# The last stage of a two-layer transformer tower: its loop written out, its gathers reading their offsets from the table of places

## The chip, the cores and the metric

The kernel runs on one core of one Trainium2 chip. The metric is the device time of one execution in microseconds, as the median of several runs.

## The reference

The reference is a small tower: a token mixer, two attention blocks and two feed-forward blocks over 16 x 256 = 4096 tokens of 512 channels, with a layer norm after each block. The change concerns only the end of the last block, a mixture of 8 experts of which each token uses 2. Cut to that:

```python
probs = jax.nn.softmax(logits, axis=-1)
topv, topi = jax.lax.top_k(probs, K)                      # K = 2
topv = topv / jnp.sum(topv, axis=-1, keepdims=True)
w_dense = jnp.zeros((t, e), ht.dtype).at[jnp.arange(t)[:, None], topi].set(topv)
...
moe = jnp.einsum('te,ted->td', w_dense, eo)               # two experts' outputs, weighted
sh = jax.nn.silu(ht @ sw_gate) * (ht @ sw_up) @ sw_down
return (moe + sh).reshape(b, s, d)
...
h = _layernorm(h + _L1_ffn_ref(h, ...), axis=-1)          # (x - m) / sqrt(v + eps)
```

## The kernel before

The kernel is written engine by engine, with every wait put in by hand. Its stages follow each other with a barrier of all engines between them: token mixer and first attention, first feed-forward and second attention, the experts, and last `combine`, the only function that the diff touches.

When `combine` starts, three tables lie in the on-chip memory. `res` (`e_res` in the trace) holds for each of the 4096 tokens the residual plus the shared expert's output, as 32 token tiles of 128 tokens by 512 channels. `place` (`e_place`, 128 x 2 x 32, uint32) holds for each token the row numbers of its two expert outputs in `ys`, a scratch tensor in device memory. `share` holds the two weights. The experts have written `ys` before.

`combine` takes the 32 tiles in half-groups of 4; two half-groups (`half` 0 and 1) make a group of `NB` = 8 tiles with a set of buffers each, so that one half-group is gathered while the other is computed. Each engine runs a function `body(i, half, more)` for the half-groups in turn; a helper `groups` calls it, in a hardware loop (`Fori`) over the first three groups and written out for the last.

- POOL (GpSimd) gathers. `gather(t, b)` copies the two columns of `place` for tile `t` into a small tile `pl[b]` (`f_pl`, 128 x 2; L2297), waits for the copy, and issues two indirect DMAs (L2301), each of which fetches 128 rows of 2 KB from `ys` into `g[b][0]` or `g[b][1]` (`f_g`). Ahead of the loop it gathers all 8 tiles of the first group. In `body` it waits until DVE has used up the buffers of this half-group, gathers the half-group's next four tiles, then raises the half-group's variances to the power -0.5 (L2311) and multiplies them with the negated means (the product `nmr`, `f_nmr`, L2313).
- DVE waits for the eight gathers of a half-group, adds weight x first row to `res` (first additions, L2328, four instructions), waits for the store that last read these rows of `o`, adds weight x second row (second additions, L2334, into `o`, `f_o`), and takes mean and variance (L2338 to L2345).
- ScalarE waits for the product and normalises the four tiles in place (L2354).
- SP stores the four tiles to `out` (L2366), 1 MB at a time.

So POOL's order of work within a half-group is: 4 x (copy, gather, gather) for the half-group after next, then power and product for the present one. The expert stage has a form close to the changed one: L2066 issues 64 indirect scatters written out, each with an offset column of `addr` (`e_addr`, 128 x 2 x 32) itself.

Of the kernel before, what the change touches and what calls it, by code (L numbers as in the profile page):

```python
# [13 lines left out]
P = 128  # L14
# [38 lines left out]
def carry_wait(eng, passed):  # L53


    eng.sem_inc(passed, 1)  # L56
# [1586 lines left out]
TT = T // P  # L1643
# [12 lines left out]
def experts(nc, w_in, rms_in, router_in, tri_in, small_in, tok_in, ident_in, h3, token_list, ys, out):  # L1656

    with ExitStack() as octx:
        om = Memory(nc, octx)
        res = om.sb("e_res", [P, TT, D])
        place = om.sb("e_place", [P, 2, TT], mybir.dt.uint32)
        share = om.sb("e_share", [P, 2, TT])
        with ExitStack() as ctx:
            expert_items(nc, Memory(nc, ctx), res, place, share, w_in, rms_in, router_in, tri_in, small_in, tok_in,
                         ident_in, h3, token_list, ys)
        with ExitStack() as ctx:  # L1670
            combine(nc, Memory(nc, ctx), res, place, share, ys, out)
# [584 lines left out]
def combine(nc, m, res, place, share, ys, out):  # L2256


    GROUP = 4
    NB = 2 * GROUP  # L2260
    g = [[m.sb(f"f_g{k}{n}", [P, D]) for k in range(2)] for n in range(NB)]
    pl = [m.sb(f"f_pl{n}", [P, 2], mybir.dt.uint32) for n in range(NB)]
    st = m.sb("f_st", [P, NB, 6])
    mv = m.sb("f_mv", [P, NB, 2])
    nhalf = m.sb("f_nhalf", [P, GROUP])
    nmr = m.sb("f_nmr", [P, NB])
    o = m.sb("f_o", [P, NB, D])

    copied = m.sem("f_copied")
    dve_passed = m.sem("f_dve_passed")  # L2270
    pool_passed = m.sem("f_pool_passed")
    landed = [m.sem(f"f_landed{n}") for n in range(2)]
    chain = m.sem("f_chain")
    var = m.sem("f_var")
    rstd = m.sem("f_rstd")
    shift = m.sem("f_shift")
    normed = m.sem("f_normed")
    stored = [m.sem(f"f_stored{n}") for n in range(2)]
    rows = ys.rearrange("s p r d -> (s p r) d")
    out_v = out.rearrange("b (t p) d -> p (b t) d", p=P)  # L2280
    block = m.ctx.enter_context(nc.Block())

    def groups(eng, body):

        with eng.Fori(0, TT // NB - 1) as i:  # L2285
            body(i, 0, True)
            body(i, 1, True)
        body(TT // NB - 1, 0, False)
        body(TT // NB - 1, 1, False)

    @block.gpsimd
    def _(pool):
        pool.memset(nhalf[:, :], -0.5).then_inc(copied, 1)
        pool.wait_ge(copied, 1)

        def gather(t, b):
            pool.tensor_copy(pl[b][:, :], place[:, :, bass.ds(t, 1)].rearrange("p k o -> p (k o)")).then_inc(copied, 1)  # L2297
            pool.wait_ge(copied, t + 2)  # L2298
            carry_wait(pool, pool_passed)
            for k in range(2):  # L2300
                pool.indirect_dma_start(g[b][k][:, :], None, rows, bass.IndirectOffsetOnAxis(pl[b][:, k:k + 1], 0))\  # L2301
                    .then_inc(landed[b // GROUP], 16)

        def body(i, half, more):
            if more:
                pool.wait_ge(chain, i * 8 + (half * 4 + 2))
                for b in range(half * GROUP, (half + 1) * GROUP):
                    gather(i * NB + (NB + b), b)
            m_, v_ = [mv[:, half * GROUP:(half + 1) * GROUP, k] for k in range(2)]
            pool.wait_ge(var, i * 2 + (half + 1))  # L2310
            pool.tensor_tensor(v_, v_, nhalf[:, :], ALU.pow).then_inc(rstd, 1)  # L2311
            pool.wait_ge(rstd, i * 2 + (half + 1))
            pool.tensor_tensor(nmr[:, half * GROUP:(half + 1) * GROUP], m_, v_, ALU.mult).then_inc(shift, 1)  # L2313

        for b in range(NB):
            gather(b, b)
        groups(pool, body)

    @block.vector
    def _(dve):  # L2320
        def body(i, half, more):
            c = Chain(dve, chain, i * 8 + half * 4)
            bufs = range(half * GROUP, (half + 1) * GROUP)
            group = slice(half * GROUP, (half + 1) * GROUP)
            dve.wait_ge(landed[half], i * (GROUP * 32) + GROUP * 32)
            for b in bufs:
                t = i * NB + b
                ins = dve.scalar_tensor_tensor(g[b][0][:, :], g[b][0][:, :], share[:, 0, bass.ds(t, 1)],  # L2328
                                               res[:, bass.ds(t, 1), :].rearrange("p o d -> p (o d)"), ALU.mult,
                                               ALU.add)  # L2330
            c(ins)
            dve.wait_ge(stored[half], i * 16 + 1)
            for b in bufs:
                ins = dve.scalar_tensor_tensor(o[:, b, :], g[b][1][:, :], share[:, 1, bass.ds(i * NB + b, 1)],  # L2334
                                               g[b][0][:, :], ALU.mult, ALU.add)
            c(ins)
            for b in bufs:
                ins = dve.bn_stats(st[:, b, :], o[:, b, :])  # L2338
            c(ins)
            carry_wait(dve, dve_passed)  # L2340
            for b in bufs:
                ins = dve.bn_aggr(mv[:, b, :], st[:, b, :])  # L2342
            c(ins)
            dve.tensor_scalar(mv[:, group, 0], mv[:, group, 0], -1.0, None, ALU.mult)  # L2344
            dve.tensor_scalar(mv[:, group, 1], mv[:, group, 1], LN_EPS, None, ALU.add).then_inc(var, 1)  # L2345

        groups(dve, body)

    @block.scalar
    def _(act):  # L2350
        def body(i, half, more):
            act.wait_ge(shift, i * 2 + (half + 1))
            for b in range(half * GROUP, (half + 1) * GROUP):
                act.activation(o[:, b, :], o[:, b, :], ACT.Identity, bias=nmr[:, b:b + 1], scale=mv[:, b, 1:2])\  # L2354
                   .then_inc(normed, 1)

        groups(act, body)

    @block.sync
    def _(sp):  # L2360
        for half in range(2):
            sp.sem_inc(stored[half], 1)

        def body(i, half, more):
            sp.wait_ge(normed, i * NB + (half + 1) * GROUP)
            sp.dma_start(out_v[:, bass.ds(i * NB + half * GROUP, GROUP), :], o[:, half * GROUP:(half + 1) * GROUP, :])\  # L2366
              .then_inc(stored[half], 16)

        groups(sp, body)
        for half in range(2):  # L2370
            sp.wait_ge(stored[half], 16 * (TT // NB) + 1)
# [114 lines left out]
```

## Time and profile before

| | |
|---|---|
| median of 3 runs | 3578.44 us (3575.04 to 3580.21) |
| the profiled execution | 3572.54 us |
| its span in the trace | 3570.5 us |
| granted TensorE clock, mean share | 0.951 |
| the last stage, `combine` | from 3427.8 us to the span's end |
| instructions in the trace | 58942 |

The span runs from the first to the last instruction of the trace; the profiled execution's time is a little longer than it. All rows below come from this one execution. Times within the trace are counted from the start of the span.

### The profile page before, as it was taken

Reading aid. Unit: us, or ns where it says so; the run is one execution under the profiler, and the core shown is the slowest. Engines: PE = TensorE matmul, PEld = TensorE weight load, DVE = VectorE, ACT = ScalarE, POOL = GpSimd, SP = SyncE. Lnnn points to the kernel's source line nnn. Section 1 sums busy time; section 2 is a strip of 40 time slices with the busy share of each in tenths; the row PEclk is TensorE's granted clock in tenths of the full one; section 3 lists DMA queues with packets and bytes.
Section 4 is the critical chain, followed back from the end, with each engine's and each line's share of the span. In section 5 each row is a group of like instructions: output and inputs, shape, how many; then the busy total and the mean of one; then the engine's idle time right before and its main releaser. Section 6 shows DMA issues by size and latency. Waiting matters only on the chain. (4 is left out here: it accounts for less than half of the span.)

```text
span 3570.5 us, 58942 instructions
## 1 busy us (share of the span) xinstructions
PE 2948.6 (83%) x18910; PEld 2546.8 (71%) x18926; DVE 2584.9 (72%) x6815; ACT 1577.0 (44%) x4548; POOL 959.7 (27%) x1195
## 2 busy tenths in 40 slices
PE   4767999999999999999769888898855898898830
PEld 4767888888888888888657777777733777777720
DVE  9976777777777777777667788778746556666635
ACT  5533444444444444444345666656643234444412
POOL 0002333333333333333222222222212512222145
PEclk9999999999999999999979999999967999999965
DMA  2221000000000000000100000000031024444445
GB/s 84 80 84 38 19 18 18 18 10 14 14 18 18 18 18 18 18 18 18 57 13 25 13 25 25 25 25 13 19 108 40 1 64 172 164 164 172 157 131 186
DMA packets 121378, 190.81 MB, mean 53 GB/s; under 512 B 74865, under 2 KB 77554, under 8 KB 115090
## 3 DMA queue, kind: packets, MB, share of 16 engines
q1 hardware_dynamic: 106642, 147.96, 12.5%
q0 software_dynamic: 14592, 41.04, 4.2%
q8 instruction: 77, 1.26, 0.1%
q14 instruction: 67, 0.55, 0.0%
HBM read 131.22 MB, written 57.75 MB: 53 GB/s over the span
## 5 line engine op out<-in xcount | busy, mean ns | idle before, releaser
L835 POOL TENSOR_TENSOR turn<-turn 128x256 f32<-128x256 f32 x272 | 200.9, 738 | 795.2 <-DVE turn L900 795.2
L430 PE MATMUL proj<-xTh,wqh 128*128 128x256 f32 x1024 | 298.0, 291 | 0.0
L432 PE MATMUL proj<-xTh,wql 128*128 128x256 f32 x1024 | 289.3, 283 | 0.0
L431 PE MATMUL proj<-xTl,wqh 128*128 128x256 f32 x1024 | 289.3, 282 | 0.0
L990 DVE TENSOR_SCALAR prob<-prob,inv 128x128 f32<-128x128 f32 (+1 forms) x512 | 254.2, 536 | 9.1
L430 PE MATMUL acc<-woh,oTh 128*128 128x512 f32 x512 | 226.3, 442 | 41.6 <-DVE oTl L980 37.4
L797 ACT ACTIVATE oTh<-oTp 128x256 fp32r<-128x256 f32 x256 | 98.4, 384 | 346.1 <-PE oTp L432 346.1
L971 DVE CUSTOM_DVE_ANT_0 prob<-sc,mask 128x128 f32<-128x128 f32 (+1 forms) x512 | 161.9, 353 | 121.5 <-PE sc L432 120.1
L1421 ACT ACTIVATE b_prob<-b_prob,b_mx 128x128 f32<-128x128 f32 (+1 forms) x512 | 227.1, 447 | 34.1 <-DVE b_mx L1599 32.7
L802 ACT ACTIVATE prob<-prob,mx 128x128 f32<-128x128 f32 (+1 forms) x512 | 226.8, 446 | 27.5 <-DVE mx L971 27.5
L840 POOL TENSOR_TENSOR ql<-turn,qh 128x256 fp32r<-128x256 f32 x240 | 177.1, 738 | 133.7 <-ACT qh L773 133.7
L420 PE MATMUL kps<-vv,s 128*128 128x64 f32 x512 | 136.2, 422 | 87.6 <-DVE s L296 46.1
L432 PE MATMUL acc<-woh,oTl 128*128 128x512 f32 x512 | 201.5, 394 | 0.0
L431 PE MATMUL acc<-wol,oTh 128*128 128x512 f32 x512 | 200.9, 392 | 0.0
L431 PEld LDWEIGHTS proj<-xTl,wqh 128*128 128x128 f32 x1024 | 195.7, 191 | 0.6
L430 PEld LDWEIGHTS proj<-xTh,wqh 128*128 128x128 f32 x1024 | 195.3, 191 | 0.6
L432 PEld LDWEIGHTS proj<-xTh,wql 128*128 128x128 f32 x1024 | 195.2, 191 | 0.0
L430 PE MATMUL e_gu<-e_xTh,e_wh 128*128 128x512 f32 x496 | 193.2, 389 | 1.6 <-DVE e_xTl L2210 1.6
L431 PE MATMUL e_gu<-e_xTl,e_wh 128*128 128x512 f32 x496 | 193.0, 389 | 0.0
L432 PE MATMUL e_gu<-e_xTh,e_wl 128*128 128x512 f32 x496 | 193.0, 389 | 0.0
L1350 PE MATMUL b_oTp<-b_pTh,b_vh 128*128 128x256 f32 (+1 forms) x512 | 155.8, 304 | 43.4 <-DVE b_pTl L1606 42.8
L420 PEld LDWEIGHTS kps<-vv,s 128*128 128x128 f32 x512 | 123.9, 332 | 89.6 <-issue 89.6
(375 smaller groups left out, 9936.7 us busy)
## 6 DMA issues: line engine op xcount, KB each, us to landing
e_wraw<-in_wexp SPq DMA_DIRECT2D x24, 1536.0 KB, 6.6
ys<-e_yb SPq DMA_DIRECT2D x23, 1024.0 KB, 5.3
h<-kout SPq DMA_DIRECT2D x16, 512.0 KB, 4.0
xs<-h SPq DMA_DIRECT2D x32, 256.0 KB, 3.2
res<-h SPq DMA_DIRECT2D x32, 256.0 KB, 3.8
h<-res SPq DMA_DIRECT2D x16, 512.0 KB, 2.8
b_x<-h SPq DMA_DIRECT2D x16, 512.0 KB, 4.0
h<-b_y SPq DMA_DIRECT2D x16, 512.0 KB, 3.1
```

The costliest lines, as they stand in the source:

```text
L420: mm = pe.matmul(kps[chunk % 4][:, h, :], s1[chunk % S_BUFS][:, h], vv[n % 2][:, j * HC + h, :], start=True, stop=one)
L430: pe.matmul(out, lhs[0], rhs[0], start=start, stop=False)
L431: pe.matmul(out, lhs[0], rhs[1], start=False, stop=False)
L432: return pe.matmul(out, lhs[1], rhs[0], start=False, stop=stop)
L797: act.activation(oT[0][:, :], oTp[:, 0:S], ACT.Copy).then_inc(ot_hi, 1)
L802: ins = act.activation(prob[h % 2][:, a:b], prob[h % 2][:, a:b], ACT.Exp, bias=mx[:, h % 2, t:t + 1], scale=-1.0, accum_out=sums[:, h % 2, ...
L835: pool.tensor_tensor(a, a, b, ALU.add).then_inc(rope_sum, 1)
L840: pool.tensor_tensor(lo, products(r)[0], hi.bitcast(F32), ALU.subtract).then_inc(rope_lo, 1)
L971: ins = dve.tensor_tensor_reduce(out=prob[h % 2][:, a:b], in0=sc[:, a:b], in1=mask[:, 2 * P - (b - a):2 * P], scale=-SCALE, scalar=BIG, op ...
L990: ins = dve.tensor_scalar(prob[h % 2][:, a:b], prob[h % 2][:, a:b], inv[:, h % 2, t:t + 1], None, ALU.mult)
L1350: mm = pe.matmul(o[:, first:S], v[seg.parity][a][:, t, cols], p[b][:, keys], start=r == 0 and t == 0 and n == 0, stop=r == 3 and t == 1 an ...
L1421: ins = act.activation(prob[s % 4][:, a:b], prob[s % 4][:, a:b], ACT.Exp, bias=mx[:, s % 4, t:t + 1], scale=-1.0, accum_out=sums[:, seg.pa ...
```

## The change

The helper `groups` becomes a plain Python loop, so that each engine's eight half-groups stand one after the other in its program, with waits on constants. `gather` loses the copy, the wait on it and a register count that a loop needs; the indirect DMAs take their offset column straight from `place`. The small tiles `pl` go. The wait for the memset of `nhalf` moves from POOL's start to behind the first 16 gathers.

```diff
     def groups(eng, body):
-        with eng.Fori(0, TT // NB - 1) as i:
-            body(i, 0, True)
-            body(i, 1, True)
-        body(TT // NB - 1, 0, False)
-        body(TT // NB - 1, 1, False)
+        for i in range(TT // NB):
+            for half in range(2):
+                body(i, half, i < TT // NB - 1)
 
     @block.gpsimd
     def _(pool):
-        pool.memset(nhalf[:, :], -0.5).then_inc(copied, 1)
-        pool.wait_ge(copied, 1)
+        pool.memset(nhalf[:, :], -0.5).then_inc(nhalf_set, 1)
 
         def gather(t, b):
-            pool.tensor_copy(pl[b][:, :], place[:, :, bass.ds(t, 1)].rearrange("p k o -> p (k o)")).then_inc(copied, 1)
-            pool.wait_ge(copied, t + 2)
-            carry_wait(pool, pool_passed)
             for k in range(2):
-                pool.indirect_dma_start(g[b][k][:, :], None, rows, bass.IndirectOffsetOnAxis(pl[b][:, k:k + 1], 0))\
+                pool.indirect_dma_start(g[b][k][:, :], None, rows, bass.IndirectOffsetOnAxis(place[:, k, t:t + 1], 0))\
                     .then_inc(landed[b // GROUP], 16)
...
         for b in range(NB):
             gather(b, b)
+        pool.wait_ge(nhalf_set, 1)
         groups(pool, body)
```

POOL at the start of the stage, before: the memset and the first two tiles of the eight (each row gives line, operation, output and inputs, and the semaphores waited for).

```order
L2293 MEMSET f_nhalf 128x4
L2297 COPY f_pl0<-e_place 128x2 [waits f_copied]
L2301 DMA f_g00<-ys,f_pl0 128x512 [waits f_copied]
L2301 DMA f_g10<-ys,f_pl0 128x512
L2297 COPY f_pl1<-e_place 128x2
L2301 DMA f_g01<-ys,f_pl1 128x512 [waits f_copied]
L2301 DMA f_g11<-ys,f_pl1 128x512
```

POOL at the same place in the change, up to the second half-group; the row of 16 gathers is the first group.

```order
L2289 MEMSET f_nhalf 128x4
L2293 DMA f_g<-ys,e_place 128x512 x16
L2293 DMA f_g<-ys,e_place 128x512 [waits f_chain,f_nhalf_set]
L2293 DMA f_g<-ys,e_place 128x512 x7
L2303 TENSOR_TENSOR f_mv<-f_mv,f_nhalf 128x4 [waits f_var]
L2305 TENSOR_TENSOR f_nmr<-f_mv 128x4 [waits f_rstd]
```

Where copy and pair of gathers alternated, the gathers now follow each other, and the wait for the memset stands at the seventeenth gather, together with the wait for DVE.

POOL in the loop, before: from the product of half 0 into the first two tiles of half 1.

```order
L2313 TENSOR_TENSOR f_nmr<-f_mv 128x4 [waits f_rstd]
L2306 REGISTER_ALU
L2297 ISA [waits f_chain]
L2297 COPY f_pl<-e_place 128x2
L2298 REGISTER_ALU
L2301 DMA f_g<-ys,f_pl 128x512 [waits f_copied]
L2301 DMA f_g<-ys,f_pl 128x512
L2297 ISA
L2297 COPY f_pl<-e_place 128x2
L2298 REGISTER_ALU
L2301 DMA f_g<-ys,f_pl 128x512 [waits f_copied]
L2301 DMA f_g<-ys,f_pl 128x512
```

POOL at the same place in the change: from a product to the next.

```order
L2305 TENSOR_TENSOR f_nmr<-f_mv 128x4 [waits f_rstd]
L2293 DMA f_g<-ys,e_place 128x512 [waits f_chain]
L2293 DMA f_g<-ys,e_place 128x512 x7
L2303 TENSOR_TENSOR f_mv<-f_mv,f_nhalf 128x4 [waits f_var]
L2305 TENSOR_TENSOR f_nmr<-f_mv 128x4 [waits f_rstd]
```

The wait for DVE (`f_chain`) moves from the first copy to the first gather, and of each tile's copy, register instruction and wait nothing is left. The order of gathers, power and product is the same.

## Rows read from the trace of the kernel before

**Rows 1.** The page's first part: busy us (share of the span) xinstructions, by engine.
```profile
PE 2948.6 (83%) x18910; PEld 2546.8 (71%) x18926; DVE 2584.9 (72%) x6815; ACT 1577.0 (44%) x4548; POOL 959.7 (27%) x1195
```

**Rows 2.** Chain that ended last, 3415 to 3571 us: shares by line.
```profile
by line: issue 35.5%; POOL f_g L2301 29.8%; POOL f_pl L2297 6.8%; POOL f_mv L2311 4.7%; ACT f_o L2354 2.9%; DMA out<-f_o 2.8%; DVE f_o L2334 1.8%; DVE f_st L2338 1.6%; POOLq L2298 0.5%; ACTq L1670 0.5%; POOL f_nmr L2313 0.4%; POOLq L56 0.3%
```

**Rows 3.** POOL in order of time, stage's start: start, duration, [idle before <-releaser].
```profile
3427.83 0.10 POOL L2293 MEMSET f_nhalf<- 128x4 f32 x1 [50.94 <-POOLq L1667]
3428.00 0.18 POOL L2297 COPY f_pl<-e_place 128x2 uint32<-128x2 uint32 x1
3429.02 1.06 POOL L2301 DMA_INDIRECT f_g<-ys,f_pl  x1 [0.83 <-POOL f_pl L2297]
3430.38 0.96 POOL L2301 DMA_INDIRECT f_g<-ys,f_pl  x1 [0.30 <-issue]
3431.35 0.19 POOL L2297 COPY f_pl<-e_place 128x2 uint32<-128x2 uint32 x1
...
3434.58 0.19 POOL L2297 COPY f_pl<-e_place 128x2 uint32<-128x2 uint32 x1
```

**Rows 4.** POOL in order of time, middle of the last stage.
```profile
3470.35 0.20 POOL L2313 TENSOR_TENSOR f_nmr<-f_mv 128x4 f32<-128x4 f32 x1
...
3501.29 0.20 POOL L2313 TENSOR_TENSOR f_nmr<-f_mv 128x4 f32<-128x4 f32 x1
3501.45 0.18 POOL L2297 COPY f_pl<-e_place 128x2 uint32 x1
3502.46 1.03 POOL L2301 DMA_INDIRECT f_g<-ys,f_pl  x1 [0.82 <-POOL f_pl L2297]
3503.80 1.33 POOL L2301 DMA_INDIRECT f_g<-ys,f_pl  x1 [0.30 <-issue]
3505.13 0.53 POOL L2297 COPY f_pl<-e_place 128x2 uint32 x1
...
3510.97 0.95 POOL L2301 DMA_INDIRECT f_g<-ys,f_pl  x1 [0.31 <-issue]
...
3515.45 1.05 POOL L2311 TENSOR_TENSOR f_mv<-f_mv,f_nhalf 128x4 f32<-128x4 f32 x1
3516.57 0.20 POOL L2313 TENSOR_TENSOR f_nmr<-f_mv 128x4 f32<-128x4 f32 x1
...
3547.69 0.20 POOL L2313 TENSOR_TENSOR f_nmr<-f_mv 128x4 f32<-128x4 f32 x1
```

**Rows 5.** DVE in order of time, its first (L2328) and second (L2334) additions.
```profile
3502.88 2.74 DVE L2328 SCALAR_TENSOR_TENSOR f_g<-f_g,e_share,e_res 128x512 f32<-128x512 f32 x4 [1.83 <-DMA f_g<-ys,f_pl]
3510.24 2.78 DVE L2334 SCALAR_TENSOR_TENSOR f_o<-f_g,e_share 128x512 f32<-128x512 f32 x4 [4.62 <-DMA out<-f_o]
...
3526.30 2.74 DVE L2334 SCALAR_TENSOR_TENSOR f_o<-f_g,e_share 128x512 f32<-128x512 f32 x4 [5.53 <-DMA out<-f_o]
...
3555.43 2.74 DVE L2334 SCALAR_TENSOR_TENSOR f_o<-f_g,e_share 128x512 f32<-128x512 f32 x4 [3.56 <-DMA out<-f_o]
```

**Rows 6.** POOL in order of time, the 64 scatters of the routing.
```profile
2748.35 4.09 POOL L2066 DMA_INDIRECT token_list<-e_tok,e_addr  x1 [41.25 <-DVE e_owner L2203]
...
2755.24 0.96 POOL L2066 DMA_INDIRECT token_list<-e_tok,e_addr  x1 [0.30 <-issue]
...
2834.34 0.95 POOL L2066 DMA_INDIRECT token_list<-e_tok,e_addr  x1 [0.30 <-issue]
```

**Rows 7.** POOL grouped by line: count | busy us, mean ns | idle before.
```profile
L2297 POOL COPY f_pl<-e_place 128x2 uint32 (+1 forms) x32 | 10.4, 326 | 0.7 <-issue 0.5
```

**Rows 8.** Who waited for whom, 3425 to 3571: us in total, times, longest.
```profile
POOL f_g L2301 <- POOL f_pl L2297: 26.0, 32, 0.8
```

**Rows 9.** The stores of L2366, from issue to landing.
```profile
DMA to landing us min/median/max: 4.3/5.6/6.2
```

**Rows 10.** DMA queues, 3425 to 3571: packets, MB, share of 16 engines' time.
```profile
q0 software_dynamic: 5120, 16.78, 39.1%
q1 hardware_dynamic: 4336, 9.18, 17.0%
```

More of the change, by code:

```diff
@@ L2261, in combine @@
     g = [[m.sb(f"f_g{k}{n}", [P, D]) for k in range(2)] for n in range(NB)]
-    pl = [m.sb(f"f_pl{n}", [P, 2], mybir.dt.uint32) for n in range(NB)]
     st = m.sb("f_st", [P, NB, 6])
@@ L2267, in combine @@
     o = m.sb("f_o", [P, NB, D])
-    copied = m.sem("f_copied")
+    nhalf_set = m.sem("f_nhalf_set")
     dve_passed = m.sem("f_dve_passed")
-    pool_passed = m.sem("f_pool_passed")
     landed = [m.sem(f"f_landed{n}") for n in range(2)]
```

## The prediction

> **What bounds the kernel now.** The page's first part says that PE is busy 83% of the span and POOL 27% [rows 1], but the change touches only the last stage, where PE does nothing, so the shares of the whole span say nothing about it. I therefore read the chain that ended last, cut to the stretch from 3415 us on [rows 2]. It names two things: "issue" (35.5%) and POOL's own lines, L2301 (the gathers) with 29.8%, L2297 (the copies) with 6.8% and L2311 (the power) with 4.7%. "issue" is time in which the engine waits for nothing that the profile shows. So the last stage hangs on POOL and on the gaps between its own instructions.
>
> Next I read POOL's instructions in order of time. At the start of the stage [rows 3] a tile of tokens takes a copy (0.18 us), 0.83 us until the first gather starts, the gather, 0.30 us, the second gather, and at once the next copy: from copy to copy 3.35 us for the first tile and 3.23 us for the second (3431.35 to 3434.58). In the middle of the stage [rows 4] POOL goes copy, gather, gather four times, then power and product (1.05 + 0.08 + 0.20 us), and begins again 0.16 us after the product started. The product of the first half-group starts at 3470.35 and that of the sixth at 3547.69, so the period is 77.34 / 5 = 15.47 us per half-group. POOL never waits for another engine in between.
>
> DVE's second addition (L2334) waits for the store of two half-groups before; it starts at 3510.24 [rows 5], 4.6 us after its first addition ended, yet POOL asks for its result only at about 3517, so this wait costs nothing today. It is the next candidate, though.
>
> **The change, part by part.**
>
> *Copies removed.* 32 copies took 10.4 us [rows 7], and the gathers behind them stood 26.0 us idle [rows 8]. Such a gap does not vanish: a gather behind a gather still stands 0.30 us [rows 3]. That bounds the gain on POOL at 10.4 + 26.0 - 32 x 0.30 = 26.8 us.
>
> *Gathers that read the big table.* The trace has the same form elsewhere: the 64 scatters of L2066 take their offsets from columns of `e_addr`, which has the shape of `e_place` (2 x 32 per partition), and run without a copy. From the third at 2755.24 to the last at 2834.34 they are 61 steps in 79.10 us, 1.297 us each including some disturbed ones; an undisturbed step is 0.96 + 0.30 = 1.26 us [rows 6]. I take 1.26 and price disturbance by itself. Bounds: below, the 0.95 + 0.30 = 1.25 us of a present gather [rows 3]; above, 1.36 us, the step of scatters if the slow first one (4.09 us) and its successor are spread over all 64.
>
> *Start of the stage.* The first gather starts at 3429.02. Without the copy it stands behind the memset at 3427.83 by a gap of the kind of 0.8 us, so at about 3428.6: 0.4 us gained. The wait on the memset moves behind 16 gathers and is met by then.
>
> *Between product and next gather.* Today the gather starts 1.17 us after the product's start (3501.29 to 3502.46) [rows 4]. Without the copy it is at least 0.20 + 0.30 = 0.50 us and at most 0.20 + 0.83 = 1.03 us; I take 0.8, nearer to the upper row, since this gather too sits behind an instruction that is no gather.
>
> *Disturbance by DVE.* DVE's additions run in bursts of 2.74 us, two per half-group [rows 5]. Beside them a copy took 0.53 instead of 0.18 us and one gather 1.33 instead of 0.96, but another gather (3510.97, inside the burst that began at 3510.24) took 0.95 [rows 4]. Undisturbed, today's period would be 1.17 us up to the first gather, 3.23 - 1.00 = 2.23 for the first tile's gathers, 3 x 3.23 for the other tiles, 0.02, and 1.12 from power to product: 14.23 us. So disturbance and loop together cost 1.24 us of the 15.47. The gathers' share in the period shown is 0.07 + 0.37 = 0.44 us (1.03 and 1.33 over 0.96), the rest are copies. Without copies more gathers fall into bursts: bounds 0.44 and 1.24, I take 0.8, between them, since a gather is shown both hit and spared. A rule speaks against the change here: the Trainium skill, "SBUF — State Buffer", section "Who interferes with whom", says that DVE and GpSimd share one port pair as an exclusive lock, for DVE instructions with two SBUF inputs against a GpSimd instruction that reads SBUF. By that rule gathers, as readers of offsets, would stand still for whole bursts (rival 5); the copy of 0.53 us agrees with it, the gather of 0.95 us inside a burst doesn't.
>
> *Sum on POOL.* Period: 0.8 + (8 x 1.26 - 0.30 = 9.78) + 0.02 + 1.12 + 0.8 = 12.52 us, against 15.47. First product: 3428.6 + (24 x 1.26 - 0.30 = 29.94) + 1.6 (two half-groups of disturbance) + 0.02 + 1.12 = 3461.3, against 3470.35: 9.0 us earlier. Five periods give 5 x 2.95 = 14.7 us more. Together 23.7 us at the sixth product. What follows it (today 3547.69 to the span's end at 3570.5: ScalarE, the sixth store, the last additions at 3555.43 [rows 5], the norm, the last store) holds neither copies nor gathers and keeps its 22.8 us; the seventh half-group's norm lies inside it as it does now.
>
> *Does the next wait take over?* From a product's start to the end of the addition that waits for its store: from 3501.29 to 3510.24 it is 8.95 us until DVE starts, from 3516.57 to 3526.30 it is 9.73 us [rows 4, 5], and the burst takes 2.74 us: 11.7 to 12.5, I take 12.0 us. POOL wants that result after the next product: 12.52 + 0.8 = 13.3 us. With 0.1 to 0.8 us for the gather to see it, the slack is 0.5 to 1.2 us with 12.0, and gone with 12.5. It holds if a store takes little longer. The stores land 4.3 to 6.2 us after issue [rows 9], the 4.3 with no gathers beside it. If the excess over 4.3 grows with the rate of gathers (15.47 / 12.52 = 1.24), 0.3 to 0.4 us is added: just hidden.
>
> *Loops written out.* SP, ScalarE and DVE lose register and branch instructions. These engines are waited for by nobody in the middle of the stage, so I cost this at nothing; were that cover gone, it would shorten the 8.95 us between a product and DVE's start, of which these instructions are a part that I don't price: they are only removed, so it can't be a loss. On POOL they are in the 1.24 us above. The stages before are the same instructions.
>
> Profiled execution: 3572.5 - 23.7 = 3548.8 us. The median of the three runs shown lies 5.9 us above that execution, so for such runs 3578.4 - 23.7 = 3554.7 us.
>
> **Rivals.** A change of under 0.2% (7 us) can't be told from none.
>
> 1. *The store becomes the bound.* The 16 engines need 2.84 us for a store (17.0% of 146 us for 9.18 MB) and 0.89 us for a gather (39.1% of 146 us for 64) [rows 10]: 8 x 0.89 + 2.84 = 9.96 us per half-group, less than 12.5, so the engines as a whole don't bind. But a store that shares them evenly with waiting gathers takes 2 x 2.84 + (4.3 - 2.84) = 7.1 us, one more than now. The loop over two half-groups is then 12.0 + 1.0 + (0.1 to 0.8) + 11.7 (block of gathers, power, disturbance) = 24.8 to 25.5 us, a period of 12.4 to 12.8: still the sum, give or take 1.5 us. Only with a third share, 3 x 2.84 + 1.46 = 10.0 us, does it bind: 28.4 / 2 = 14.2 us, 9.0 + 5 x 1.27 = 15 us gained, 3563 us. For it speaks that DVE already waits for stores; against it, that they land within 6.2 us at today's rate.
> 2. *POOL is freer than I price it:* gap 0.5, disturbance 0.45, period 11.9, held at about 12.1 by the store: 9.5 + 5 x 3.4 = 26.5 us, 3552 us.
> 3. *The other side: reading the big table costs per gather what the copy cost.* If the 0.83 us gap is the price of a fresh offset rather than of a gather behind a copy, every gather has it: step 0.96 + 0.83 = 1.79, block 8 x 1.79 - 0.83 = 13.5, period 16.2, first product 3.1 us later, in all 3.1 + 5 x 0.75 = 7 us slower, 3585 us. It decides from a step of 1.26 + 23.7 / 64 = 1.63 us on. The scatters' 1.26 us from a table of that shape speaks clearly against it.
> 4. *Straight code has to be fetched,* the price perhaps that of the first scatter (4.09 - 0.96 = 3.1 us). To eat 23.7 us it would have to occur eight times on POOL; 64 scatters written out show it once, at their start. Two or three of them: 14 to 17 us gained, 3563 us.
> 5. *Gathers are locked out for whole bursts.* Then a period is 11.72 + 2 x 2.74 = 17.2 us, 5 x 1.7 us more than today, and the start of the stage gives nothing back: 9 us slower, 3587 us. The same lock would make today's period 14.23 + 5.48 = 19.7 us, and it is 15.47.
>
> **How the numbers follow.** The sum as it stands (19 to 26 us gained) 0.74; rival 1 with the third share 0.08 and rival 4 in its mild form 0.05 (13 to 19 us gained); rival 2, 0.06; about nothing, with a step between 1.5 and 1.7 us or rival 3 at its 7 us, 0.04; rival 5, or 3 and 4 in a harder form, slower, 0.03. So faster 0.93, same 0.04, slower 0.03. For the range I take the ends of the unknown costs, 26.5 us from the fastest run shown (3575.0) and 17 us (a step of 1.36 us: 64 x 0.10 less) from the slowest (3580.2): 3548 to 3563.
>
> **What would show it.** POOL: no L2297 copies, gathers 1.26 us apart, the product's period 12 to 13 us, the first product at about 3461. DVE's wait for `out<-f_o` should grow or stay, and the gather after a product start within 0.8 us of it. I am wrong if gathers show gaps above 0.30 us inside a block of eight, if the first gather of a block regularly waits for DVE's second addition (rival 1), or if the time from the sixth product to the end is no longer 22.8 us.

## The result and the profile after

| | before | after |
|---|---|---|
| median | 3578.44 us (5 runs, 3575.04 to 3588.61) | 3554.74 us (5 runs, 3551.07 to 3557.74) |
| ratio after / before | | 0.9928, 95% interval 0.9911 to 0.9945 |
| span of the profiled execution | 3570.5 us | 3549.0 us |
| last stage, from POOL's memset to the span's end | 142.67 us | 116.64 us |
| first product after the memset | 42.52 us | 33.11 us |
| period from product to product (first to sixth) | 15.47 us | 12.17 us |
| sixth product to the span's end | 22.81 us | 22.66 us |

The change made the kernel faster by 23.7 us of the median; by the ratio's interval, 20 to 32 us. Within the profiled executions the last stage lost 26.03 us: 9.41 up to the first product, 16.5 in five periods, 0.15 behind the sixth product. The spans differ by less, 21.5 us, because the changed execution reached its last stage 4.53 us later. The code ahead of that stage is the same. Seven further profiles (the changed kernel and the experiments below) have their first gather anywhere from 3426.1 to 3434.4 us, against 3429.0 before, so a shift of this size needs no cause in the change. Where a difference is a few microseconds, I therefore read the length of the stage and not the total.

The chain that ended last, cut to the last stage, answers to [rows 2]. The copies have left it, the gathers' share has gone from 29.8% to 48.3% (of a shorter stretch), and "issue" from 35.5% to 15.2%:

```profile
by line: POOL f_g L2293 48.3%; issue 15.2%; POOL f_mv L2303 6.8%; ACT f_o L2347 3.8%; DMA out<-f_o 3.2%; DVE f_o L2327 2.1%; DVE f_st L2331 1.9%; POOL f_nmr L2305 1.0%; ACTq L1670 0.5%; DVE f_mv L2335 0.3%; POOLq L1670 0.2%; DVE f_mv L2337 
```

POOL in order of time answers to [rows 3] and [rows 4]: the start of the stage, the first product, and places in the middle (start, duration, and in brackets the idle time before and what ended it).

```profile
3432.36 0.10 POOL L2289 MEMSET f_nhalf<- 128x4 f32 x1 [48.32 <-POOLq L1667]
3433.06 1.05 POOL L2293 DMA_INDIRECT f_g<-ys,e_place  x1 [0.60 <-issue]
3434.42 0.97 POOL L2293 DMA_INDIRECT f_g<-ys,e_place  x1 [0.30 <-issue]
...
3465.47 0.20 POOL L2305 TENSOR_TENSOR f_nmr<-f_mv 128x4 f32<-128x4 f32 x1
3465.82 1.01 POOL L2293 DMA_INDIRECT f_g<-ys,e_place  x1 [0.15 <-issue]
...
3487.85 1.52 POOL L2303 TENSOR_TENSOR f_mv<-f_mv,f_nhalf 128x4 f32<-128x4 f32 x1
3489.45 0.40 POOL L2305 TENSOR_TENSOR f_nmr<-f_mv 128x4 f32<-128x4 f32 x1
3490.08 1.01 POOL L2293 DMA_INDIRECT f_g<-ys,e_place  x1 [0.23 <-DVE f_o L2327]
...
3502.32 0.20 POOL L2305 TENSOR_TENSOR f_nmr<-f_mv 128x4 f32<-128x4 f32 x1
3502.67 1.01 POOL L2293 DMA_INDIRECT f_g<-ys,e_place  x1 [0.15 <-issue]
...
3511.57 1.39 POOL L2293 DMA_INDIRECT f_g<-ys,e_place  x1 [0.30 <-issue]
3512.98 1.38 POOL L2303 TENSOR_TENSOR f_mv<-f_mv,f_nhalf 128x4 f32<-128x4 f32 x1
...
3526.34 0.20 POOL L2305 TENSOR_TENSOR f_nmr<-f_mv 128x4 f32<-128x4 f32 x1
```

There are three things to see. Gathers follow each other at 3434.42 - 3433.06 = 1.36 us at first and 1.26 us where undisturbed, with 0.30 us between them. Between a product and the next gather there is 0.15 us idle: 0.35 us from start to start (3465.47 to 3465.82, 3502.32 to 3502.67), once 0.63 us (3489.45 to 3490.08), where the product took 0.40 us and POOL waited 0.23 us for DVE's second addition. And the power instruction, 1.05 us before in [rows 4], now takes 1.52 and 1.38 us.

DVE in order of time answers to [rows 5]:

```profile
3487.06 2.74 DVE L2327 SCALAR_TENSOR_TENSOR f_o<-f_g,e_share 128x512 f32<-128x512 f32 x4 [4.38 <-DMA out<-f_o]
...
3498.60 2.74 DVE L2327 SCALAR_TENSOR_TENSOR f_o<-f_g,e_share 128x512 f32<-128x512 f32 x4 [2.85 <-DMA out<-f_o]
...
3511.37 2.74 DVE L2327 SCALAR_TENSOR_TENSOR f_o<-f_g,e_share 128x512 f32<-128x512 f32 x4 [4.07 <-DMA out<-f_o]
...
3523.28 2.74 DVE L2327 SCALAR_TENSOR_TENSOR f_o<-f_g,e_share 128x512 f32<-128x512 f32 x4 [3.21 <-DMA out<-f_o]
...
3529.23 2.73 DVE L2321 SCALAR_TENSOR_TENSOR f_g<-f_g,e_share,e_res 128x512 f32<-128x512 f32 x4
3533.86 2.74 DVE L2327 SCALAR_TENSOR_TENSOR f_o<-f_g,e_share 128x512 f32<-128x512 f32 x4 [1.90 <-DMA out<-f_o]
```

The second additions (L2327) wait for a store as before, 2.85 to 4.38 us in the middle of the stage. They now run just where POOL wants to compute its power: the burst of 3487.06 to 3489.80 covers the power of 3487.85. The stores themselves land as before in [rows 9]:

```profile
DMA to landing us min/median/max: 4.2/5.4/6.1
```

POOL's instructions grouped by line (count, busy us and mean ns, idle before):

```profile
L2293 POOL DMA_INDIRECT f_g<-ys,e_place x64 | 64.9, 1014 | 19.1 <-issue 18.9 <-DVE f_o L2327 0.2
...
L2303 POOL TENSOR_TENSOR f_mv<-f_mv,f_nhalf 128x4 f32<-128x4 f32 x8 | 10.5, 1318 | 11.6 <-DVE f_mv L2338 11.5
```

The 64 gathers took 64.9 us; 64 x 0.955 us would be 61.1. Eight powers took 10.5 us; 8 x 1.05 would be 8.4.

### The profile page after: what moved, and what is told of

It reads as the page before. It is cut to its first block and busy times, and to the rows that moved or that the text cites. A ratio compares the mean times of both kernels' runs of the same rounds, so it can differ in the third digit from the quotient of the medians.

```text
span 3549.0 us, 58710 instructions
## 1 busy us (share of the span) xinstructions
PE 2951.6 (83%) x18910; PEld 2549.5 (72%) x18926; DVE 2584.6 (73%) x6815; ACT 1577.2 (44%) x4548; POOL 950.5 (27%) x1163
```

## The experiments

Every stage length below counts from POOL's memset to the span's end unless it says otherwise, and every one is from one profiled execution. The diffs of experiments 2 to 6 are shortened; experiments 3 to 6 also lay out the small tiles and `o` as separate tiles, one for each set, and leave out a semaphore instruction on DVE ahead of the means and variances.

**1. Loops written out, copies kept.** The kernel before, with one part of the change alone:

```diff
     def groups(eng, body):
-        with eng.Fori(0, TT // NB - 1) as i:
-            body(i, 0, True)
-            body(i, 1, True)
-        body(TT // NB - 1, 0, False)
-        body(TT // NB - 1, 1, False)
+        for i in range(TT // NB):
+            for half in range(2):
+                body(i, half, i < TT // NB - 1)
```

> This is the kernel before with one half of the change: the loops are written out for all tiles, the copies and the waits on them stay. The last stage (from POOL's memset of f_nhalf to the span's end) took 142.7 us before and 116.6 us after, a period from product to product 15.47 and 12.17 us. Theory A (the gain is the copies and the idle time of the gathers behind them; the loop cost POOL only some register instructions): period 15.2 to 15.4, stage 141 to 142.5 us, time as before within 0.1%. Rival B (the loop's register instructions and branches made a good part of the gaps, since a register instruction stood between each copy and its gather): gaps of 0.83 us shrink to about 0.5, period 14 or less, stage 133 us or less.

Measured: ratio to before 0.9998 (interval 0.9985 to 1.0012), stage 141.65 us, period (3550.33 - 3473.86) / 5 = 15.29 us. Theory A holds. POOL in order of time, one tile and a half, and the sixth product:

```profile
3473.86 0.20 POOL L2311 TENSOR_TENSOR f_nmr<-f_mv 128x4 f32<-128x4 f32 x1
3474.00 0.18 POOL L2295 COPY f_pl<-e_place 128x2 uint32<-128x2 uint32 x1
3475.00 1.03 POOL L2299 DMA_INDIRECT f_g<-ys,f_pl  x1 [0.82 <-POOL f_pl L2295]
3476.34 1.11 POOL L2299 DMA_INDIRECT f_g<-ys,f_pl  x1 [0.30 <-issue]
3477.44 0.54 POOL L2295 COPY f_pl<-e_place 128x2 uint32<-128x2 uint32 x1
...
3550.33 0.20 POOL L2311 TENSOR_TENSOR f_nmr<-f_mv 128x4 f32<-128x4 f32 x1
```

The register instruction between copy and gather is gone, and the gap is still 0.82 us. Writing the loops out gave 1.0 us of the 26.0, if one execution of each tells a difference this small; two pauses of POOL behind a product, 0.23 us each before the change (3486.26 and 3517.00), are gone. The other 25.0 us are the copies and what stood behind them. The other half alone, gathers from the table within the loop, wasn't tried.

One thing that the change removes is not a register count: `carry_wait` is an increment of a semaphore (L56), an instruction of its own that stands between the wait for the copy and the gather, and this experiment keeps it. The chain of the kernel before, in order of time (start, duration, what), shows the gap around it:

```profile
3501.48 0.17 POOL f_pl L2297
...
3501.69 0.77 issue
3502.46 0.28 POOL f_g L2301
```

The semaphore instruction itself is at 3501.67 and takes 0.02 us. In the program it stands behind the wait, and it starts 0.02 to 0.03 us after the copy's end, whether the copy took 0.18 or 0.54 us. So the wait seems to be over by then, and the 0.77 us lie between this instruction and the gather. In the experiment it is the same: the instruction at 3474.21, the gather at 3475.00.

**2. Copies kept, one tile ahead.** The changed kernel with a copy between the pairs of gathers again, but of the next tile's offsets, and without the semaphore instruction behind the wait:

```diff
         def gather(t, b):
+            if t + 1 < TT:
+                copy(t + 1)                 # pl[t + 1] <- place[:, :, t + 1], one small tile for each t
+            pool.wait_ge(copied, t + 1)     # the copy of t, made a tile earlier
             for k in range(2):
-                ...IndirectOffsetOnAxis(place[:, k, t:t + 1], 0))
+                ...IndirectOffsetOnAxis(pl[t][:, k:k + 1], 0))
```

> The changed kernel with a copy again ahead of each pair of gathers, but of the next tile's offsets, into a small tile of its own for each of the 32 tiles. So the order copy, gather, gather is that of before, yet no gather waits for a copy just made. Theory A (the 0.83 us ahead of a gather was the wait for the copy right before it to finish): the gather behind a copy starts 0.15 to 0.3 us after it; period 12.17 + 4 x 0.2 to 0.3 us, 13.0 to 13.5, stage 123 to 126 us. Rival B (any gather behind an instruction that is no gather stands about 0.8 us, as the prediction assumed): gaps of 0.8 us again, period about 15.2, stage about 141 us.

Measured: stage 123.19 us, period (3533.78 - 3467.92) / 5 = 13.17 us; median 3553.25 us of 3 runs, ratio to before 0.9939 (0.9921 to 0.9957). The numbers are theory A's; its cause is shown only in part, as said below. POOL in order of time, and grouped by line:

```profile
3467.92 0.20 POOL L2315 TENSOR_TENSOR f_nmr<-f_mv 128x4 f32<-128x4 f32 x1
3468.06 0.18 POOL L2294 COPY f_pl<-e_place 128x2 uint32<-128x2 uint32 x1
3468.41 1.03 POOL L2303 DMA_INDIRECT f_g<-ys,f_pl  x1 [0.17 <-POOL f_pl L2294]
3469.75 1.25 POOL L2303 DMA_INDIRECT f_g<-ys,f_pl  x1 [0.30 <-issue]
...
3533.78 0.20 POOL L2315 TENSOR_TENSOR f_nmr<-f_mv 128x4 f32<-128x4 f32 x1
```

```profile
L2303 POOL DMA_INDIRECT f_g<-ys,f_pl x64 | 67.8, 1059 | 15.3 <-issue 10.0 <-POOL f_pl L2294 5.3
...
L2294 POOL COPY f_pl<-e_place 128x2 uint32<-128x2 uint32 x32 | 9.7, 305 | 0.1
```

The gather starts 0.17 us after the copy, with the same order of copies and gathers as before the change. So the 0.83 us is not the price of a gather behind an instruction that is no gather. It belongs to the wait for the copy just made and the semaphore instruction behind that wait, which this kernel lacks as well. Which of the two it is stays open, as no run has one without the other. For the semaphore instruction speaks that a gather of the changed kernel which waits for DVE's addition, without such an instruction between, starts 0.28 us after that addition's end (3489.80 to 3490.08).

Of the 25.0 us, the two together are 141.65 - 123.19 = 18.5 us (the idle time of gathers behind a copy fell from 26.0 to 5.3 us, and the gathers themselves took 3.3 us longer, 67.8 against 64.5), and the copies themselves, with the disturbance that they meet or pass on, are 123.19 - 116.64 = 6.6 us. The medians alone would have misled: this kernel's lies 1.5 us below that of the changed one, though its last stage is 6.6 us longer. The ratios, each to the kernel before in runs of its own, put it about 4 us behind (0.9939 against 0.9928), with intervals that overlap.

**3. Power and product off POOL.** The changed kernel with the square root on ScalarE, reciprocal and product on DVE:

```diff
 POOL
-            pool.tensor_tensor(v_, v_, nhalf[:, :], ALU.pow).then_inc(rstd, 1)
-            pool.wait_ge(rstd, ...)
-            pool.tensor_tensor(nmr[...], m_, v_, ALU.mult).then_inc(shift, 1)
 ScalarE
+            act.activation(v_, v_, ACT.Sqrt).then_inc(rstd, 1)
 DVE
+            dve.wait_ge(rstd, ...)
+            c(dve.reciprocal(v_, v_))
+            dve.scalar_tensor_tensor(nmr[...], m_, -1.0, v_, ALU.mult, ALU.mult).then_inc(shift, 1)
```

> The changed kernel with POOL's power and product taken away: ScalarE takes the square root of the four variances, DVE the reciprocal and the product, POOL only gathers. Theory A (POOL is still the bound of the changed stage, each half-group 8 gathers plus about 2 us of power, product and gaps): period from store to store 10.3 to 10.9 us instead of 12.2, stage 105 us (103 to 108), time 11 us below the changed kernel. Rival B (the wait for the store or the DMA engines already bind at about 12 us): period stays at 11.7 or above, stage 113 us or more.

Measured: stage 107.02 us, 9.6 us less than the changed kernel; median 3534.84 us (4 runs), ratio to before 0.9885 (0.9868 to 0.9902). The first gather of the fourth half-group and of the eighth, with the last gather:

```profile
3465.67 0.95 POOL L2289 DMA_INDIRECT f_g<-ys,e_place  x1 [0.30 <-issue]
...
3508.54 0.95 POOL L2289 DMA_INDIRECT f_g<-ys,e_place  x1 [0.30 <-issue]
...
3518.12 1.02 POOL L2289 DMA_INDIRECT f_g<-ys,e_place  x1 [0.30 <-issue]
```

The period is (3508.54 - 3465.67) / 4 = 10.72 us, so period and stage are as theory A has them: POOL bounds the changed stage too. Who waited for whom, from 3425 us on:

```profile
DVE f_g L2308 <- DMA f_g<-ys,e_place: 28.0, 7, 18.0
POOL f_g L2289 <- issue: 19.8, 64, 0.6
...
DVE f_mv L2325 <- ACT f_mv L2334: 2.2, 8, 0.3
```

DVE no longer waits for any store (its wait for `out<-f_o`, 20.7 us in the changed kernel, has no row), only for gathers. With the norm no longer behind a block of gathers, a half-group's store starts earlier. So this kernel loosens the store's loop as well as POOL's; it rules out the DMA engines as the bound, and the wait for the store is left to experiment 4. The time fell by more than the stage and than the 11 us expected: 15 us by the ratios. The profiled execution was the slowest of the four, and the stage is known from it alone. This is the fastest version measured.

**4. Four sets of the output tile.** The changed kernel with `o`, `st`, `mv` and `nmr` four times instead of twice:

```diff
+    SETS = 4
...
-            dve.wait_ge(stored[half], i * 16 + 1)
+            if h >= SETS:
+                dve.wait_ge(stored[s], h // SETS * 16)     # s = h % SETS
```

> The changed kernel with four sets of the output tile and the statistics instead of two, so that DVE's second additions wait for a store of four half-groups before. Theory A (that wait had slack in the middle of the stage and counts only at the end, where DVE waited 1.9 us): period 12.0 to 12.3, stage 114 to 115.5 us. Rival B (the store's loop is the bound of the changed kernel, as POOL waited once for DVE's second addition): period 11.7 or less, stage 112 us or less.

Measured: stage 111.90 us, period 11.91 us (first product 3458.37, sixth 3517.91); median of 2 runs 3542.39 us, ratio to before 0.9907 (0.9883 to 0.9931). Neither expectation fits. The period lies between the two; the stage is as short as rival B wanted it, but most of that is not in the periods. POOL grouped by line, and DVE's second additions of the seventh half-group, then both additions of the last:

```profile
L2289 POOL DMA_INDIRECT f_g<-ys,e_place x64 | 65.5, 1023 | 19.0 <-issue 19.0
...
L2302 POOL TENSOR_TENSOR f_mv<-f_mv,f_nhalf 128x4 f32<-128x4 f32 x8 | 8.3, 1039 | 9.1 <-DVE f_mv L2330 9.0
```

```profile
3510.13 2.74 DVE L2320 SCALAR_TENSOR_TENSOR f_o<-f_g,e_share 128x512 f32<-128x512 f32 x4
...
3519.55 2.74 DVE L2314 SCALAR_TENSOR_TENSOR f_g<-f_g,e_share,e_res 128x512 f32<-128x512 f32 x4 [3.46 <-DMA f_g<-ys,e_place]
3522.33 2.74 DVE L2320 SCALAR_TENSOR_TENSOR f_o<-f_g,e_share 128x512 f32<-128x512 f32 x4
```

The power is back at 1.04 us in the mean, from 1.32, while the gathers' sum rose by 0.6 us. POOL had waited for DVE just once in the five periods of the changed kernel, 0.23 us, so POOL's own waiting explains little of the 0.26 us. The second additions, no longer held up by a store, moved away from POOL's power: those from 3510.13 to 3512.87 are over when it runs at 3516.78. At the end, the changed kernel's first addition of the last half-group started 4.4 us after the last gather (3529.23, against 3523.69 + 1.16), since DVE still had the half-group before it to do, late by its wait for a store; here it starts 2.8 us after it, and the wait of 1.90 us that followed is gone. From the sixth product to the end it is 19.4 instead of 22.7 us. My theory A had counted only the 1.90.

**5. First additions left out.** The changed kernel with one of DVE's two bursts per half-group taken away:

```diff
-            for b in bufs:
-                ins = dve.scalar_tensor_tensor(g[b][0], g[b][0], share[...], res[...], ALU.mult, ALU.add)
+            ins = dve.memset(junk[:, :], 0.0)
             c(ins)
```

> The changed kernel without DVE's first additions (weight x first row + residual is left out, so the output lacks the residual and the first weight; a memset of one column stands in their place): one of DVE's two bursts per half-group goes, everything else stays. In the changed kernel the 64 gathers took 64.9 us in all, 3.8 us over 64 x 0.955, and power 1.36 to 1.52 us instead of 1.05. Theory A (POOL's excess over its undisturbed durations is DVE's additions): the gathers' sum falls to 62 to 63.5 us, the excess about halved, period 11.6 to 12.0. Rival B (the excess comes with the traffic of stores and gathers, which stays): sum 64.5 us or more, period 12.1 or more.

Measured: period 11.79 us, stage 113.58 us (one run of 3545.98 us). POOL grouped by line:

```profile
L2290 POOL DMA_INDIRECT f_g<-ys,e_place x64 | 62.1, 971 | 19.1 <-issue 18.9 <-DVE f_o L2319 0.2
...
L2303 POOL TENSOR_TENSOR f_mv<-f_mv,f_nhalf 128x4 f32<-128x4 f32 x8 | 9.9, 1237 | 12.1 <-DVE f_mv L2329 12.0
```

The gathers' excess over 61.1 us fell from 3.8 to 1.0 us with the same stores and the same gathers in flight; the power, which meets the second additions, kept most of its excess (9.9 us). Theory A holds, with more of the gathers' excess gone (2.8 of 3.8 us) than the half that it expected: it is DVE's additions that hold POOL up.

**6. The last half-group tile by tile.** The third experiment, with the last four tiles as four units of one tile, each with a semaphore of its own:

```diff
-    for h in range(NH):                                    # 8 half-groups of 4 tiles
+    units = [(h * GROUP, GROUP) for h in range(7)] + [(t, 1) for t in range(28, 32)]
+    for u, (t0, n) in enumerate(units):
```

> The kernel of the third experiment (power and product off POOL) whose last half-group is computed, normalised and stored tile by tile as its gathers land, instead of all four tiles at a time. Theory A (behind the last gather only a chain of work stands, in the third experiment 21.6 us, which is mostly the four tiles' worth of each step): from the last gather's end to the span's end 9 to 13 us, stage 96 to 99 us, time 8 to 11 us below the third experiment. Rival B (the waits between DVE's small steps, once per tile, make DVE the bound behind the last gather): 15 us or more behind the last gather, stage 101 us or more.

Measured: from the first gather to the span's end 104.29 us, against 106.31 in the third experiment; from the last gather's end 18.7 us; median 3537.75 us (4 runs), ratio to before 0.9900 (0.9882 to 0.9918), no better than the third. Rival B's bounds are met (15 us or more behind the last gather, stage 101 us or more): DVE is the bound there. DVE at the end (the last instruction of the seventh half-group, then each tile's first addition), and POOL's last gather:

```profile
3518.87 0.16 DVE L2329 SCALAR_TENSOR_TENSOR f_nmr<-f_mv 128x4 f32<-128x4 f32 x1
3518.95 0.74 DVE L2309 SCALAR_TENSOR_TENSOR f_g<-f_g,e_share,e_res 128x512 f32<-128x512 f32 x1
...
3522.40 0.74 DVE L2309 SCALAR_TENSOR_TENSOR f_g<-f_g,e_share,e_res 128x512 f32<-128x512 f32 x1
...
3525.60 0.75 DVE L2309 SCALAR_TENSOR_TENSOR f_g<-f_g,e_share,e_res 128x512 f32<-128x512 f32 x1
...
3528.82 0.74 DVE L2309 SCALAR_TENSOR_TENSOR f_g<-f_g,e_share,e_res 128x512 f32<-128x512 f32 x1
```

```profile
3515.72 0.95 POOL L2287 DMA_INDIRECT f_g<-ys,e_place  x1 [0.30 <-issue]
```

DVE is busy with the half-group before until 3518.95, 2.3 us after the last gather ended, and then each tile costs it 3.2 to 3.5 us. Of that its wait for ScalarE's square root is 0.27 to 0.51 us; the rest is mostly DVE's own work, and not the waits that rival B names. In the third experiment DVE had waited for the last gathers to land, and then did the four tiles at once:

```profile
3523.71 2.74 DVE L2308 SCALAR_TENSOR_TENSOR f_g<-f_g,e_share,e_res 128x512 f32<-128x512 f32 x4 [1.62 <-DMA f_g<-ys,e_place]
```

From there to the end of its last instruction (3532.99) that took 9.3 us; tile by tile the same work takes from 3518.95 to 3532.11, 13.2 us. So the 2.3 us by which DVE began earlier behind the last gather are more than spent, and what the end gained (18.7 us against 21.6) comes from the smaller last normalisation and store.

## Why the prediction was right, and where not

The forecast was 3554.7 us; the median is 3554.74. That closeness is chance: the stage lost 26.0 us where the sum had 23.7, and the profiled execution, forecast at 3548.8 us, took 3551.07. The medians of single kernels move by some microseconds with the start of the last stage. The mechanism was right. Step by step:

*POOL bounds the stage.* Right, before and after. In the middle of the changed stage it waited for nobody but 0.23 us; taking power and product off it (experiment 3; 1.5 us per half-group up to the product's start) shortened the period by 1.45 us, and taking the wait for the store away (experiment 4) by no more than 0.26 us.

*Copies and gaps removed, with 26.8 us as a ceiling.* Right: 25.0 us net came from there (experiment 1 against the changed kernel), with the semaphore instruction, which the prediction doesn't name, among what was removed.

*Gathers that read the big table take 1.26 us a step.* Right; rival 3 is out. Gathers whose offsets lie in a small tile (experiment 2) and gathers from the table show the same undisturbed 0.95 us.

*Start of the stage, first gather 0.4 us earlier.* 0.49: it came 0.70 us after the memset (3433.06), where 1.19 us stood before.

*Between product and next gather, 0.8 us within 0.50 to 1.03.* This is the step that failed: 0.35 us, outside my bounds. I took the gap of 0.83 us for something that belongs to a gather behind an instruction that is no gather. Experiment 2 shows that it doesn't: a gather that doesn't depend on the copy in front of it, and has no semaphore instruction between, starts 0.17 us after it. And a lower bound of 0.20 + 0.30 took the 0.30 us between two gathers for a minimum, which it isn't behind a short instruction. The error is 0.45 us per period, 2.2 us in five. The sum was too small by 2.3 us: these 2.2, the 0.4 that the first product came earlier than forecast and 0.15 at the end, less about 0.5 by which the disturbance was larger than my 0.8 us.

*Disturbance by DVE, 0.8 us.* The size was right, the place half wrong. The five blocks of gathers from the first product on lasted 10.41, 9.79, 10.76, 10.29 and 10.07 us, 0.48 over 9.78 in the mean; the power and its product took 0.37 us over their 1.12; the wait and a longer product added 0.06 at one place. So 0.35 + 9.78 + 0.48 + 0.02 + 1.12 + 0.37 + 0.06 = 12.18 us, the measured period. I had looked for the excess only on gathers and copies, since before the change the power never met a burst. Rival 5, whole bursts, is out. Experiment 5 takes away additions with two inputs from the on-chip memory and with them most of the gathers' excess. The Trainium skill's "SBUF — State Buffer", section "Who interferes with whom", names that pair, a DVE instruction with two SBUF inputs against a GpSimd instruction that reads SBUF. The runs agree on who meets whom. For the gathers they don't show a lock of the whole burst: taking away half of the bursts took 2.8 us off 64 gathers, where eight bursts last 8 x 2.74 = 21.9 us.

*The store's wait costs nothing, slack 0.5 to 1.2 us.* Half right. The gather behind a product started 0.28 to 1.33 us after the burst had ended, so the slack was about as small as forecast and gone at one product, and stores landed no later (4.2 to 6.1 us). But the wait decides when DVE's second burst runs, and it put it on POOL's power: experiment 4 took it away and gained 0.26 us per period and 3.3 us at the end. Rival 1, the store as the bound, is out.

*Loops written out, nothing.* 1.0 us of 142.7 (experiment 1): 0.18 us per period. What went for it are the three turns of the loop on each engine, with their register instructions. The Trainium skill, "Runtime: NRT & Kernel Launch", section "Instruction fetch mechanics", gives as one reason why runtime control flow is expensive that a taken branch breaks sequential prefetch, if its target lies outside the fetched window. No run here shows such a fetch. Rival 4, code that has to be fetched, didn't occur: no gather of the changed kernel took more than 1.47 us, and no gap between two gathers of a block was over 0.31 us.

*The end of the stage keeps its 22.8 us.* Right, 22.66: in both kernels DVE's last second additions end their wait when the sixth store lands, 7.74 and 7.52 us after the sixth product.

## What to carry to other kernels

A copy just ahead of the gather that needs it can cost far more in idle time than in work: 32 copies of 0.3 us cost 25 us here, of which 18.5 went when the same copies were issued one tile ahead, without the semaphore instruction. That isn't so for every wait of an engine on its own result: the product that waits for the power starts 0.07 to 0.08 us after it. So first ask whether the consumer can read the source itself, and if not, issue the producer one step early, and look at what else stands between a wait and the instruction that it is for. When pricing a gap, look for a second place with the same pair of instructions but without the dependence, before taking the gap for the price of the pair.

A wait that nobody waits behind may still set when a burst runs on an engine whose instructions slow those of the bound one, as DVE's additions did with POOL's power here; its cost then shows up as a longer instruction elsewhere.

## What the runs showed of the hardware

- A gather of POOL behind a copy that it waits for, with a semaphore instruction behind the wait, starts 0.81 to 0.83 us after the copy's end in the last stage; behind a copy that it doesn't wait for, without that instruction, 0.15 to 0.17 us; behind a product 0.15 us; behind a gather 0.30 us.
- A gather that waited for DVE's addition, without a semaphore instruction between, started 0.28 us after the addition's end.
- An indirect DMA of 128 rows holds POOL 0.95 to 0.96 us, whether a row has 4 bytes (the scatters of [rows 6]) or 2 KB (the gathers), and whether its offsets come from a tile of 8 bytes or a table of 256 bytes per partition.
- POOL's power on 128 x 4 elements took 1.01 to 1.06 us alone and up to 1.52 us beside DVE's second additions.
